# The last three early products of each layer issued one pair of edge tiles earlier, each with its own wait

### What does this kernel compute?

```python
def _gine_layer(x, src, dst, edge_attr, eps, We, be, W1, b1, gamma, beta, W2, b2):
    e = edge_attr @ We + be
    m = jax.nn.relu(x[src] + e)
    agg = jax.ops.segment_sum(m, dst, num_segments=x.shape[0])
    h = ((1.0 + eps) * x + agg) @ W1 + b1          # all nodes
    mu = jnp.mean(h, axis=0)                       # statistics over all nodes
    var = jnp.mean(jnp.square(h - mu), axis=0)
    h = (h - mu) * jax.lax.rsqrt(var + BN_EPS) * gamma + beta
    h = jax.nn.relu(h)
    return jax.nn.relu(h @ W2 + b2)
```

### What does the change do?

Product 9 moves from behind pair 0 of f = 0 to ahead of it, product 10 from behind pair 1 to behind pair 0, and product 11 from behind pair 0 of f = 1 to behind pair 1 of f = 0, ahead of the branch. In layers 1 to 3 the waits change too: product 9 (bank `ps[4]`) waits for all pick relus but the last, product 10 (`ps[5]`) for all, and product 11 (`ps[3]`, the bank of the picked sums) also for the copy of that bank. VectorE's statistics and ScalarE's copies of the three products stay where they are, at the end of f = 1.

```diff
-    EARLY_LAST = {(0, 0): 9, (0, 1): 10, (1, 0): 11}
+    EARLY_LAST = {-1: 9, 0: 10, 1: 11}
...
             def fine_sums(l, j):
                 f = fine_of(l, j)
+                if f == 0:
+                    early_sum(l, EARLY_LAST[-1])
                 for p in range(PAIRS):
                     if p == 1:
                         fold_sets(l, j)
...
                     ins = sum_tiles(l, j, range(p * PAIR, (p + 1) * PAIR))
                     if p == PAIRS - 1:
                         ins.then_inc(parts_done, 1)
-                    if (f, p) in EARLY_LAST:
-                        early_sum(l, EARLY_LAST[f, p])
+                    if f == 0 and p in EARLY_LAST:
+                        early_sum(l, EARLY_LAST[p])
...
                 elif l in MIXED:
-                    pe.wait_ge(pick_relu, QB[l + 1] * SW)
-                    pe.wait_ge(pick_out, QB[l + 1])
+                    pe.wait_ge(pick_relu, QB[l + 1] * SW - (1 if e == BESIDE_FOLDS else 0))
+                    if e == NE1 - 1:
+                        pe.wait_ge(pick_out, QB[l + 1])
```

### What did one profiled run look like?

One profiled execution on the slowest core, in us unless ns is written; L12 is line 12 of the kernel. 1 busy time (PEld: TensorE's weight loads), 2 busy tenths in 40 slices (PEclk: granted clock), 3 DMA queues, 4 the chain that ended last, 5 costly groups with the idle time before them and its releaser, 6 DMA issues.

```text
span 1675.9 us, 21200 instructions
## 1 busy us (share of the span) xinstructions
PE 1443.3 (86%) x6734; PEld 603.8 (36%) x6734; DVE 1201.6 (72%) x2421; ACT 922.0 (55%) x1151; POOL 1027.1 (61%) x1070
## 2 busy tenths in 40 slices
PE   2787988879798988989889999897989989898597
PEld 2233333335443332323433333234423323244264
DVE  7688788986667777677486877675778777674644
ACT  3545454444445775767447767674467766573221
POOL 2777777777236777776066777772367777760133
PEclk9897999988998999999989999999999999898799
DMA  8666777787357777776377877784578777867443
GB/s 266 198 194 193 209 210 209 209 261 212 108 163 219 230 216 222 224 223 201 83 227 207 236 234 224 228 248 109 169 223 234 231 229 225 257 185 258 167 144 106
DMA packets 119091, 343.20 MB, mean 205 GB/s; under 512 B 20712, under 2 KB 24892, under 8 KB 118718
## 3 DMA queue, kind: packets, MB, share of 16 engines
q0 software_dynamic: 85248, 278.41, 56.9%
q1 hardware_dynamic: 32318, 60.78, 11.4%
q10 hardware_dynamic: 1408, 2.56, 0.5%
HBM read 323.61 MB, written 19.96 MB: 205 GB/s over the span
## 4 chain that ended last, share of the span: by engine, by line
PE 45%; DVE 18%; POOL 11%; issue 9%; DMA 8%; ACT 7%; DVEq 1%; POOLq 0%; SPq 0%; ACTq 0%
PE ps L1931 42%; POOL ring L897 11%; DVE ring L1108 10%; ACT ring L1712 6%; DMA ring<-x_table,idxT 5%; DVEq L1139 1%; DVE aggT L1526 1%; PE ps L2008 1%; DVE aggT L1148 1%; PE ps L2098 1%; DVE ring L1454 1%; DMA zT<-slot_table 1%; DMA ring<-in_x 1%; PE ps L2417 0%; DMA x_table<-ring 0%
## 5 line engine op out<-in xcount | busy, mean ns | idle before, releaser
L897 POOL DMA_INDIRECT ring<-x_table,idxT x1014 | 985.1, 972 | 478.5 <-issue 295.1
L1108 DVE SCALAR_TENSOR_TENSOR ring<-ps,wT,ring 128x512 f32<-128x512 f32 x930 | 626.9, 742 | 127.9 <-DMA ring<-x_table,idxT 122.8
L1712 ACT ACTIVATE ring<-ring 128x1536 f32<-128x1536 f32 x322 | 469.9, 1479 | 262.6 <-DVE ring L1108 261.8
L1931 PE MATMUL ps<-ring,onehot 128*32 128x512 f32 x2028 | 380.6, 642 | 131.9 <-ACT ring L1712 119.2
L1931 PE MATMUL ps<-zT,xT 128*32 128x512 f32 (+2 forms) x752 | 284.6, 604 | 0.0
L1931 PE MATMUL ps<-ring,zT 128*128 128x512 bf16 x1080 | 270.7, 381 | 2.2
L1752 ACT ACTIVATE zT<-ps 128x512 f32<-128x512 f32 x336 | 193.2, 595 | 134.5 <-PE ps L1931 130.3
L1931 PEld LDWEIGHTS ps<-ring,onehot 128*32 128x32 f32 x2028 | 60.1, 110 | 331.6 <-ACT ring L1712 274.9
L1931 PE MATMUL ps<-w,zT 128*125 128x512 f32 (+2 forms) x320 | 149.4, 631 | 15.1 <-ACT zT L1842 15.1
L1931 PEld LDWEIGHTS ps<-ring,zT 128*128 128x128 bf16 x1080 | 92.9, 98 | 185.5 <-ACT zT L1752 77.6
L1931 PE MATMUL ps<-aggT,w 128*128 128x256 f32 (+2 forms) x512 | 148.6, 439 | 6.0 <-DVE aggT L1148 6.0
(11 more groups left out here) (330 smaller groups left out, 1359.4 us busy)
## 6 DMA issues: line engine op xcount, KB each, us to landing
ring<-x_table,idxT POOLq DMA_INDIRECT x1014, 3.7
zT<-slot_table SPq DMA_DIRECT2D x36, 312.5 KB
w<-in_L_gnn_W SPq DMA_DIRECT2D x8, 1024.0 KB, 10.9
ring<-in_L_ffn_W SPq DMA_DIRECT2D x16, 512.0 KB, 9.6
x_table<-ring SPq DMA_DIRECT2D x24, 250.0 KB
x_table<-ring SPq DMA_DIRECT2D x9, 256.0 KB
stage<-in_x ACTq DMA_DIRECT2D x9, 256.0 KB
pair_table<-mix SPq DMA_DIRECT2D x9, 256.0 KB
```

Source lines behind the costliest of these rows:

```text
L897: gp.indirect_dma_start(out=to, out_offset=None, in_=table[:, :], in_offset=bass.IndirectOffsetOnAxis(ap=idx, axis=0)).then_inc(done, 16)
L1108: ins = v.scalar_tensor_tensor(out=at[:, x, :], in0=terms[:, :], scalar=wT[:, c, u:u + 1], in1=at[:, x, :], op0=ALU.mult, op1=ALU.add)
L1712: a.activation(at, at, ACT.Relu).then_inc(relu_done, 1)
L1931: return nc.tensor.matmul(o, lhsT, rhs, start=start, stop=stop)
```

### How long did it take before?

| | us |
|---|---|
| median of 3 runs | 1674.14 (1672.67 to 1676.91) |
| profiled execution, its own time | 1677.64 |
| its span | 1675.9 |
| TensorE (PE) busy | 1443.3 (86%) |
| VectorE (DVE) busy | 1201.6 (72%) |
| GpSimd (POOL) busy | 1027.1 (61%) |
| ScalarE (ACT) busy | 922.0 (55%) |
| PE's share of the chain that ended last | 45% |

### What happened to the run time?

Run time stayed within half a per cent, down by 0.47%.

The changed kernel takes 1666.63 us (median of 8 runs, 1662.31 to 1673.54) against 1675.24 us for the kernel before (8 runs, 1670.89 to 1677.34); the ratio is 0.9953, 95% interval 0.9936 to 0.9971, that is 7.9 us faster (4.9 to 10.7 us). Its profiled execution took 1669.38 us, with a span of 1667.6 us.

A forecast was written before the change was run, and what follows sets the result against it. TensorE was taken to set the pace at each layer's end. Idle filled, 1.75 + 1.55 + 1.55 + 1.19 = 6.0 us, plus half a microsecond of overlap made 6.5 us: 1667.6 us forecast, range 1664.0 to 1671.5.

The forecast's parts named there:

- The idle ahead of the pair: Ends of layers 1 to 3, TensorE ahead of pair 0: product 9 fills idle of 1.75, 1.55 and 1.55 us.
- half a microsecond in all layers together: Last step of the layers: its pairs now stand together on TensorE and may overlap better, perhaps half a microsecond in all.
- The looser waits: Layers 1 to 3: product 9 no longer waits for ScalarE's 0.60 us copy of the picked sums, so it fills the gap.
- the one for layer 0: End of layer 0: TensorE sets the pace; 1.19 us of idle ahead of pair 1 are won, 1.66 around the branch stay.
- The way to the other side: Each layer: product 9 delays pair 0 and folds by 1.99 us, branch adds 1.66; about 1683 us, chance of slower 0.04.

### Why was the prediction right, and where it was not?

Main cause: at the end of layers 1 to 3 TensorE set the pace and stood idle for 1.75 us while ScalarE copied the picked sums and made the relu of the next pair of edge tiles. The change puts product 9, of 1.99 us, into that idle, and moves product 11 out of the last step to ahead of the runtime branch. "The end of a layer" is here the stretch from that copy (in layer 0, from the fold ahead of the last two steps) to the first of the four products left over. The four ends became 1.95, 2.29, 1.68 and 1.69 us shorter, 7.61 us in all, beside a measured gain of 7.9 us (4.9 to 10.7).

The idle ahead of the pair. The prediction counted 1.75 us in layer 1 and, from the durations of copy and relu, 1.55 in layers 2 and 3, filled by product 9; the rows show 1.75 in each. With product 9 alone moved ahead, the ends of layers 2 and 3 became 1.46 and 1.57 us shorter and the kernel ran at 0.9964 of the time of before, about 6 us faster. This step was right and is the larger part. That layers 2 and 3 then came out at 1.68 and 1.69 us, so near to 1.55, is partly luck. In layer 2, 0.83 us more were won because the sums of three pairs now stand together, for which the prediction had half a microsecond in all layers together; and 0.89 us were lost to a new wait for the last relu, which it did not have.

The looser waits. The prediction let product 9 start without the copy of the picked sums. With the products at their new places and the old waits, product 9 waited 0.89 us for that copy in layer 2, and the ends of layers 1 to 3 were 0.93 us longer. Of the 1.7 us that layers 2 and 3 gained each, the old waits would have kept back more than half. The time (0.9981 of before against 0.9953) points the same way, but the two intervals overlap.

Layer 0. The step that failed is the one for layer 0: TensorE sets the pace there too, the 1.19 us of idle ahead of pair 1 are won and the 1.66 us around the branch stay. Both idles came out nearly as forecast (none, and 1.61 us), but they are not what the layer gained. The last relu ends 10.53 us behind the fold before and 10.55 after, and between 10.50 and 10.76 in every kernel tried, because it waits for VectorE's edge terms. The end shrank by 1.95 us since TensorE has less left to do behind that relu, 2.15 us instead of 3.91: product 11 is out of the way. With product 11 alone moved, the 1.19 us stayed and the end of layer 0 was 1.72 us shorter; with product 9 alone moved it was 0.27 us longer. The prediction took every product as a block that moves up when idle is filled; where the last relu sets the pace, only what stands behind it matters.

The branch. In layer 1 the kernel before stood 0.41 us at the branch, for which the prediction had no term; with that filled too, layer 1 gave 2.29 us for 1.75. With 9 and 10 moved and 11 left behind the branch, nothing was gained (0.9996). TensorE then stood still at the branch for 3.30 us in layer 0 and 1.92 in layer 1, of which at most 0.7 us in layer 0 was a wait for data, and in layer 0 the granted clock was 0.50 behind it, which cost another 1.4 us. In the changed kernel, with product 11 ahead of the branch, the idle was 1.61 us and none. The page "Runtime: NRT & Kernel Launch" of the Trainium skill, section "Instruction fetch mechanics", says that a taken branch to a target outside the instruction window has to wait for a fetch of that target. The gaps at this branch in layers 0 and 1 are compatible with that, but no run here tells such a fetch from the register load that precedes the branch, and why layers 2 and 3 show no gap stays open.

The ends and the time. Product 11 moved by itself shortened the ends by 4.5 to 4.7 us in two profiled executions, and the time stayed the same (1.0001 and 0.9990). So product 11 alone is not the cause, and a gain in the ends need not arrive in the time. What goes with the loss is TensorE's granted clock: over 12 executions its mean was 0.937 with product 11 alone moved, against 0.941 for the kernel before beside it, which is worth up to some 6 us of 1674 (an estimate: 0.004 of the span); a second time it was 0.938 against 0.940. The products behind the layer ends show where: they began at a granted clock of 0.5 in seven of eight layers of these two profiles, against two of four before, at 1.69 us each. The changed kernel's mean clock, 0.9405, lies with the 0.941 and 0.940 of the kernel before in other sets of executions, so nothing says that its gain is a gift of the clock. What decides the clock stays open; the prediction had no term for it, and that the clock did not take the gain back here was not foreseen.

The way to the other side. The prediction feared that product 9 would hold up the pair and the folds behind it by 1.99 us. In layer 2 the fold stood 4.41 us behind the start of ScalarE's copy before and 4.52 us after: 0.11 us. But the fear named the right chain: in layers 2 and 3 the changed kernel now waits 0.89 us for the last relu, which hangs on the fold. With the fold put ahead of product 10 the ends of layers 1 to 3 fell by another 0.64, 0.51 and 1.09 us.

The sum was 6.5 us; the terms measured in the ends make 7.6. The mechanism in layers 1 to 3 was right; the mis-sized terms are layer 0 (1.95 for 1.19, by another way) and layer 1 (2.29 for 1.75).

### What carries over to other kernels?

Read idle time on the engine that sets the pace, and ask which later work could start before the event that ends the idle; then give that work only the waits of the buffers that it touches, since a wait too many took 0.93 us from each of these layer ends, of the 1.7 us gained in two of them. Where another engine's last result sets the pace, ask instead what stands behind that result. Work put ahead of a runtime branch can cover the branch; work taken from there lays it bare. A gain read in one stretch of one profile should be held against the times of many runs: of the kernels tried here, one with product 11 alone moved and one with 9 and 10 moved had ends 2 to 5 us shorter and the same time.

### What did the runs show of the hardware?

With products 9 and 10 moved and 11 left behind it, one and the same branch left TensorE idle for 3.30 us in layer 0 (0.7 of them ahead of the end of a relu), 1.92 in layer 1 and not at all in layers 2 and 3 of the same execution, with the same products and pairs issued ahead of it. The profile put the longest gap down to that relu, which had ended 2.6 us before the gap did.

TensorE's granted clock fell from 1.00 to 0.5 (from 2.4 to 1.2 GHz) behind most layer ends, after a run of busy time and two short waits, of 0.7 and 1.34 us (in layer 0 0.7 and 1.8 to 2.0), but not behind all: the first 32 records there took 6.37 or about 8.06 us in the same kernel, and the second dense matrix that follows 34.57 us where the clock stayed up and up to 37.6 where it did not. The changed kernel's profiled execution kept the clock at 1.00 through the last layer's end; that is 1.69 + 2.80 = 4.5 of the 5.3 us by which its tail was shorter. The two other kernels whose product 9 starts early with the new wait and whose time fell (product 9 alone; folds ahead of product 10) kept it there too (34.57 us each), the remaining ones not throughout; with one profiled execution of each it stays open whether that belongs to the change or to the moment, and so it is not counted as a cause above. Over all its executions the changed kernel's clock was 0.9405, against 0.941 and 0.940 for the kernel before in two other sets of executions.
